# A routing row spread over partitions by a DMA round trip in place of a matmul, with part of its steps one chunk later

## The chip, the core and the metric

The kernel runs on one NeuronCore of a Trainium2 chip. TensorE (PE) multiplies, with its weight loads shown as PEld; VectorE (DVE) and ScalarE (ACT) work on tiles in SBUF and PSUM; GpSimd (POOL) and SyncE (SP) mostly issue DMAs here. Each engine runs its own instruction stream in order, and the streams wait for each other through semaphores. The metric is the device time of one execution in microseconds; lower is better.

## The reference, cut to what matters

`x` has 4 batches of 512 rows by 256 columns, `cond_8` is 4 x 8. Four layers follow, each added to its own input:

```
w, sel = top_k(softmax(cond), 2)          # per batch: two experts and their shares
x = x + sum over the two experts of w * (gelu(x Wg) * (x Wu)) Wd  + the same MLP with shared weights
x = x + MLP1[argmax(cond)](x)             # silu, one expert per batch, with biases
x = x + x (sum_g cond[g] * W2[g] * mask)^T + bias
x = x + x W_base^T + b_base + low-rank part weighted by cond
```

The routing of a batch is thus a row of 13 numbers: two shares, two expert numbers of the first layer, one expert number of the second, and the eight values of `cond`. The expert numbers choose which weights are loaded; the shares and the eight values are multiplied into tiles, so they must stand on all 128 partitions.

## The kernel before, in words

**Tiling.** One batch is 512 columns. The first layer's hidden size is cut into 24 chunks of 128 for each batch: 8 chunks of the shared MLP, 8 of the first expert, 8 of the second. All products are made of three passes (high times high, low times high, high times low) of numbers split into a high and a low part. For chunk i, PE computes gate and up (12 matmuls of 512 columns, lines 991 to 993, into `bank_a` and `bank_b`) and then, one chunk behind, the down product of chunk i-1 (6 matmuls, lines 1009 to 1013, into `out`). `batch(0, ...)` is the first batch, written out; batches 1 to 3 run in a loop, with the other layers' work between the chunks.

**What one chunk asks of the other engines.** ACT applies the activation (line 473), splits the weights for chunk i+2 (`w_hi`, line 465), and makes the high part of the hidden tile (`hid_hi`, line 478). DVE multiplies the hidden tile (`hid`, line 606, or 604 with the expert's share), makes the low part of the weights for chunk i+2 (`w_lo`, line 593), and the low part of the hidden tile (`hid_lo`, line 611). PE's down product of chunk i waits for `hid_hi` and `hid_lo` of chunk i.

**What is inserted between the chunks.** The order of the work is written out by hand: tables such as `PREP_AT`, `X_TURN_AT`, `X_HI_AT` and `X_LO_AT` say after which chunk of the first batch a piece of preparation stands. `x_turn_blocks` (line 807) turns the input of batches 1 to 3, each once its DMA has landed; `later_x_lo` (line 814) makes its low part.

**The routing.** `cond_8` lies on four partitions, one for each batch. DVE finds the maximum and the top two (`route_maximum`, `route_top2`), then the shares and the row `pick` (`route_shares`, lines 870 to 876), a chain of tiny instructions that each wait for the one before. Line 879 lays the four rows on a diagonal (`pick_diag`, 4 x 52), and PE multiplies it by a matrix of ones (line 1197), which puts all four rows on all partitions of the PSUM tile `tail`. After chunk 2 DVE copies from there the expert numbers (`chosen`, line 792), all rows (`picks`, line 795), and the row of batch 0 (`mine`, line 644).

**The loads.** SP issues nearly all loads, in one stream. Weights come in pieces of two chunks (`load_piece`, lines 309 and 312: four DMAs, 768 KB) into three slots of `raw`. In the first batch it issues the input of batch 0 and pieces 0 to 3 (shared weights), then twelve DMAs for the input of batches 1 to 3 (`load_x`, line 343), then waits for `chosen`, reads the expert number into a register, and issues piece 4 (chunks 8 and 9) and the following ones with that expert's weights. POOL issues the weights of the third layer (`early`, line 424) once the input of batch 3 has been turned, because they take its place.

Of the kernel before, what the change touches and what calls it, by code (L numbers as in the profile page):

```python
# [5 lines left out]
F32 = mybir.dt.float32  # L6
# [25 lines left out]
HALF = S // 2  # L32


PREP_AT = {2: "route", 8: "bias"}
PREPS = ["x"] + [PREP_AT[i] for i in sorted(PREP_AT)]
X_TURN_AT = {2: 1, 3: 2, 5: 3}
X_HI_AT = {3: 1, 4: 2, 6: 3}
# [40 lines left out]
    return c if 0 <= c < C1 and not odd else None  # L79


ROUTE_STEPS = 13
A_STEPS = E + 3


# [23 lines left out]
def build(nc, t):  # L109
    ctx = ExitStack()  # L110
    with ctx:
        def sb(name, shape, dt=F32):
            return ctx.enter_context(nc.sbuf_tensor(name, shape, dt))

        def sem(name):
            return ctx.enter_context(nc.semaphore(name))
# [56 lines left out]
                    3: xs[:, :, :].rearrange("p k s -> p (k s)")}  # L173
        turned_w = out_sb[:, :, :].rearrange("p q d -> p (q d)")[:, 0:KIND * P]
        ident = sb("ident", [P, P])
        ones = sb("ones", [B, P])
        logits = sb("logits", [B, E])
        top_l = sb("top_l", [B, 8])
        arg_l = sb("arg_l", [B, 8], U32)
# [10 lines left out]
        wnorm = sb("wnorm", [B, 2])  # L190
        wpart = sb("wpart", [B, 2])
        warm = hid[:, 0, 0:P]
        pick_diag = sb("pick_diag", [B, B, PICK])
        picks = sb("picks", [P, B, PICK])
        chosen = sb("chosen", [1, B * 3], I32)
        y_rows = sb("y_rows", [P, B])
# [3 lines left out]
        spare = sb("spare", [P, 3])  # L200
        mine = sb("mine", [P, PICK])

        bias_dram = nc.dram_tensor("bias_rows", (B, D), F32, kind="Internal").ap()

        bank_a = [ctx.enter_context(nc.psum_tensor(f"bank_a{n}", [P, S], F32)) for n in range(2)]
# [25 lines left out]
        const_dve = sem("const_dve")  # L231
        route_step = sem("route_step")
        exp_done = sem("exp_done")
        chosen_ready = sem("chosen_ready")
        prep_step = sem("prep_step")
        split_hi = sem("split_hi")
# [64 lines left out]
        def _(sp):  # L301
# [57 lines left out]
            load_piece(3, splits_done(0, 1), *shared)  # L359
            for b in range(1, B):  # L360
                load_x(b)
            sp.wait_ge(chosen_ready, 1)
            expert_pieces(0, 0)

# [224 lines left out]
        def _(dve):  # L589
# [197 lines left out]

            def prep(what):
                dve.wait_ge(tail_ready, PREPS.index(what) + 1)
                if what == "route":  # L790
                    sums = tail[:, 0, 0:B * PICK]
                    nc.vector.tensor_copy(chosen[0:1, :].rearrange("p (b n) -> p b n", n=3),
                                          sums[0:1, :].rearrange("p (b n) -> p b n", n=PICK)[:, :, 2:5])\
                        .then_inc(chosen_ready, 1)
                    ins = nc.vector.tensor_copy(picks[:, :, :].rearrange("p b n -> p (b n)"), sums)
                else:
                    dve.wait_ge(rows_moved, 16)
                    nc.vector.tensor_tensor(bias_row[:, :], tail[0:B, 0, 0:D], bias3_b[:, :], ALU.add)\
                        .then_inc(bias_row_ready, 1)
                    dve.wait_ge(l3_hi, 1)  # L800
                    ins = nc.vector.tensor_tensor(a3_lo[:, :], a3, a3_hi[:, :].bitcast(F32), ALU.subtract)
                ins.then_inc(tail_free, 1)

            def x_turn_blocks(b):

# [41 lines left out]
            def step(ins):  # L847
                route_steps[0] += 1
                ins.then_inc(route_step, 1)
                dve.wait_ge(route_step, route_steps[0])  # L850
# [17 lines left out]
            def route_shares():  # L868

                step(nc.vector.reciprocal(wrec[:, :], wsum[:, :]))  # L870
                step(nc.vector.tensor_scalar(wnorm[:, :], top_p[:, 0:2], wrec[:, 0:1], None, ALU.mult))
                step(nc.vector.tensor_scalar(wpart[:, :], wnorm[:, :], SCALE, None, ALU.mult))
                nc.vector.tensor_copy(pick[:, 2:4], arg_p[:, 0:2])
                nc.vector.tensor_copy(pick[:, 4:5], arg_l[:, 0:1])
                nc.vector.tensor_copy(pick[:, 5:PICK], logits[:, :])
                step(nc.vector.scalar_tensor_tensor(pick[:, 0:2], wnorm[:, :], 1.0 - SCALE, wpart[:, :],
                                                    ALU.mult, ALU.add))
                dve.wait_ge(const_pool, 2)
                step(nc.vector.tensor_tensor(pick_diag[:, :, :], pick[:, :].unsqueeze(1).broadcast_to([B, B, PICK]),
                                             ident[0:B, 0:B].unsqueeze(2).broadcast_to([B, B, PICK]), ALU.mult))  # L880
                assert route_steps[0] == ROUTE_STEPS, route_steps

            def batch(b, with_tail):
                for i in range(CH):
                    n = hidden_of(b, i)
                    if i == MLP_CHUNKS:
                        dve.wait_ge(mine_staged, b + 1)
                    m = i // MLP_CHUNKS
                    hidden(b, n, weight=mine[:, m - 1:m] if m else None)
                    if first(b) and i == 0:  # L890
                        first_down_parts(1)
                        hidden_lo(b, n)
                    if i + SPLIT_AHEAD < CH:
                        split(b, i + SPLIT_AHEAD)
                    if not first(b) or i:
                        hidden_lo(b, n)
                    if first(b) and i == 0:
                        route_top2()
                        route_shares()
                    if first(b) and i in PREP_AT:  # L900
                        prep(PREP_AT[i])
                        if PREP_AT[i] == "route":
                            dve.wait_ge(tail_free, PREPS.index("route") + 1)
                            stage_mine(0)
                    if first(b) and i in X_LO_AT:
                        later_x_lo(X_LO_AT[i])
                    if first(b) and i in X_TURN_AT:
                        x_turn_blocks(X_TURN_AT[i])
                    if first(b) and i == L3_TURN_AT:
                        l3_turn_blocks()  # L910
                    if first(b) and i == L3_OPERAND_AT:
                        l3_operand()
                    if first(b) and i == L3_LO_AT:
                        l3_operand_lo()
                    if with_tail:
                        if i == 0:
                            x1(b)
                            weights_split_lo(b - 1, 3, ca_hi, ca_lo, tail[:, 1, :])
                            stage_mine(b)
                            stage_bias1(b)  # L920
                        if i == L1_AFTER:
                            l1_chunks(b, n + 1)
                        if i == X2_AT:
                            x2(b, hidden_of(b, L1_AFTER) + C1)
                        if i == OUT_AT:
                            output(b)
                    if i == C_AT:
                        c3_sum(b)
                        weights_split_lo(b, 1, c3_hi, c3_lo, c3[:, :])
                    if A_FROM <= i <= A_FROM + E + 1:  # L930
                        a2_steps(b, i)
                    if i == A_SPLIT_AT:
                        weights_split_lo(b, 2, a2_hi, a2_lo, a2[:, :])
                    if turned(i) is not None:
                        turn_chunk(b, turned(i))
                    if turned(i - 1) is not None:
                        turn_chunk_lo(b, turned(i - 1))
                    if i == XSUM_AT:
                        x_sum(b)
# [48 lines left out]
        def _(pe):  # L988
# [205 lines left out]
            def prep(what):  # L1194
                use = PREPS.index(what)
                wait(pe, tail_free, use)
                one = lambda out, lhs, rhs: nc.tensor.matmul(out, lhs, rhs, start=True, stop=True)
                if what == "x":
                    for k in range(KD):
                        pe.wait_ge(x0_in[k], 16)  # L1200
                        for q in range(NQ):
                            ins = nc.tensor.transpose(tail[:, k, q * P:(q + 1) * P], x_nat[:, 0, q, k * P:(k + 1) * P],
                                                      ident[:, :])
                        if k == 0:
                            ins.then_inc(x0_turned, 1)
                elif what == "route":
                    pe.wait_ge(route_step, ROUTE_STEPS)
                    ins = one(tail[:, 0, 0:B * PICK], ones[:, :], pick_diag[:, :, :].rearrange("p b n -> p (b n)"))
                else:

                    pe.wait_ge(l3_turn, 3)
                    rows = tail[0:B, 0, 0:D]
                    nc.tensor.matmul(rows, u3_y[:, :], b3_t[:, :], start=True, stop=False)
                    for k in range(KD):
                        ins = nc.tensor.matmul(rows, bias2_m[:, k], base_t[:, k], start=False, stop=k == KD - 1)
                ins.then_inc(tail_ready, 1)
# [69 lines left out]
```

## Time and profile before

| | us |
|---|---|
| median of 3 runs | 495.56 (495.06 to 495.82) |
| the profiled execution's own time | 494.33 |
| its span, first to last instruction | 492.5 |
| PE busy | 486.7 (99%) |
| DVE busy | 346.5 (70%) |
| ACT busy | 249.6 (51%) |
| DMA traffic | 49.71 MB |

PE is busy nearly the whole span at its full granted clock. A share of 99% leaves little to win elsewhere, but it also says that whatever makes PE wait is added to the time. Instructions are shown with a start and a duration; matmuls overlap, so their rate is read from start to start (0.23 us for 512 columns).

### The profile page before, as it was taken

Reading aid. Unit: us, or ns where it says so; the run is one execution under the profiler, and the core shown is the slowest. Engines: PE = TensorE matmul, PEld = TensorE weight load, DVE = VectorE, ACT = ScalarE, POOL = GpSimd, SP = SyncE. Lnnn points to the kernel's source line nnn. Section 1 sums busy time; section 2 is a strip of 40 time slices with the busy share of each in tenths; the row PEclk is TensorE's granted clock in tenths of the full one; section 3 lists DMA queues with packets and bytes.
Section 4 is the critical chain, followed back from the end, with each engine's and each line's share of the span. In section 5 each row is a group of like instructions: output and inputs, shape, how many; then the busy total and the mean of one; then the engine's idle time right before and its main releaser. Section 6 shows DMA issues by size and latency. Waiting matters only on the chain.

```text
span 492.5 us, 7455 instructions
## 1 busy us (share of the span) xinstructions
PE 486.7 (99%) x2284; PEld 406.7 (83%) x2284; DVE 346.5 (70%) x568; ACT 249.6 (51%) x386; POOL 29.8 (6%) x52
## 2 busy tenths in 40 slices
PE   8999999999999999999999999999999999999997
PEld 6787888888888888888888888888888888888897
DVE  4889889857536578985743757997664467898566
ACT  5556545635536354654554544555454454456452
POOL 1922000000000200000000020000000002000000
PEclk9999999999999999999999999999999999999999
DMA  8989882177220432139340232305842024320001
GB/s 233 175 204 290 204 189 65 64 171 148 71 62 0 134 103 85 45 97 193 95 128 0 64 107 74 118 20 155 144 128 64 0 64 125 109 64 0 0 2 44
DMA packets 116004, 49.71 MB, mean 101 GB/s; under 512 B 66504, under 2 KB 114768, under 8 KB 115984
## 3 DMA queue, kind: packets, MB, share of 16 engines
q1 hardware_dynamic: 112960, 44.06, 35.1%
q0 software_dynamic: 2448, 5.15, 3.5%
q10 hardware_dynamic: 576, 0.26, 0.2%
q8 instruction: 10, 0.16, 0.1%
q14 instruction: 10, 0.08, 0.1%
HBM read 47.34 MB, written 2.10 MB: 100 GB/s over the span
## 4 chain that ended last, share of the span: by engine, by line
PE 96%; DVE 1%; ACT 1%; DMA 1%; ACTq 0%; issue 0%; DVEq 0%
PE bank_a L991 10%; PE bank_a L992 10%; PE bank_a L993 10%; PE bank_b L993 10%; PE bank_b L992 10%; PE bank_b L991 10%; PE out L1009 9%; PE out L1013 9%; PE out L1010 9%; PE tail L991 1%; PE tail L993 1%; PE tail L992 1%; PE tail L1013 1%; PE tail L1009 1%; PE tail L1010 1%; DMA raw<-in_L_cond_shared_up 1%
## 5 line engine op out<-in xcount | busy, mean ns | idle before, releaser
L478 ACT ACTIVATE hid_hi<-hid 128x512 fp32r<-128x512 f32 x108 | 68.3, 632 | 108.3 <-DVE hid L604 62.8
L473 ACT ACTIVATE hid<-bank_a 128x512 f32<-128x512 f32 x96 | 57.2, 596 | 80.6 <-PE bank_a L993 80.5
L593 DVE TENSOR_TENSOR w_lo<-raw,w_hi 128x768 fp32r<-128x768 f32 x88 | 83.5, 949 | 1.3 <-ACT w_hi L465 1.3
L611 DVE TENSOR_TENSOR hid_lo<-hid,hid_hi 128x512 fp32r<-128x512 f32 x108 | 74.2, 687 | 14.0 <-ACT hid_hi L478 14.0
L604 DVE SCALAR_TENSOR_TENSOR hid<-bank_b,mine,hid 128x512 f32<-128x512 f32 x64 | 48.1, 751 | 43.3 <-PE bank_b L993 43.3
L465 ACT ACTIVATE w_hi<-raw 128x768 fp32r<-128x768 f32 x88 | 73.7, 838 | 2.6 <-DMA raw<-in_L_cond_skill_down 2.6
L991 PE MATMUL bank_a<-x_hi,w_hi 128*128 (+1 forms) x176 | 68.7, 390 | 0.0
L992 PE MATMUL bank_a<-x_lo,w_hi 128*128 (+1 forms) x176 | 68.6, 390 | 0.0
L993 PE MATMUL bank_a<-x_hi,w_lo 128*128 (+1 forms) x176 | 68.5, 389 | 0.0
L991 PE MATMUL bank_b<-x_hi,w_hi 128*128 (+1 forms) x176 | 68.5, 389 | 0.0
L992 PE MATMUL bank_b<-x_lo,w_hi 128*128 (+1 forms) x176 | 68.5, 389 | 0.0
L993 PE MATMUL bank_b<-x_hi,w_lo 128*128 (+1 forms) x176 | 68.5, 389 | 0.0
L1009 PE MATMUL out<-hid_hi,w_hi 128*128 128x512 f32 x174 | 67.8, 390 | 0.0
L1010 PE MATMUL out<-hid_hi,w_lo 128*128 128x512 f32 x174 | 67.7, 389 | 0.0
L1013 PE MATMUL out<-hid_lo,w_hi 128*128 128x512 f32 x174 | 53.6, 389 | 0.0
L606 DVE TENSOR_TENSOR hid<-bank_b,hid 128x512 f32<-128x512 f32 x32 | 22.0, 686 | 35.6 <-PE bank_b L993 35.1
L991 PEld LDWEIGHTS bank_a<-x_hi,w_hi 128*128 128x128 f32 x176 | 33.1, 188 | 6.9 <-DVE w_lo L593 0.3
L991 PEld LDWEIGHTS bank_b<-x_hi,w_hi 128*128 128x128 f32 x176 | 33.0, 188 | 6.9
L993 PEld LDWEIGHTS bank_a<-x_hi,w_lo 128*128 128x128 f32 x176 | 33.0, 188 | 6.9
L992 PEld LDWEIGHTS bank_b<-x_lo,w_hi 128*128 128x128 f32 x176 | 33.0, 188 | 6.9
L993 PEld LDWEIGHTS bank_b<-x_hi,w_lo 128*128 128x128 f32 x176 | 33.0, 188 | 6.8
L1009 PEld LDWEIGHTS out<-hid_hi,w_hi 128*128 128x128 f32 x174 | 32.7, 188 | 7.2 <-issue 0.4
(242 smaller groups left out, 708.4 us busy)
## 6 DMA issues: line engine op xcount, KB each, us to landing
raw<-in_L_cond_skill_gate SPq DMA_DIRECT2D x32, 256.0 KB, 2.9
raw<-in_L_cond_skill_up SPq DMA_DIRECT2D x32, 256.0 KB, 3.2
raw<-in_L_cond_skill_down SPq DMA_DIRECT2D x64, 128.0 KB, 3.2
raw<-in_L_cond_shared_down SPq DMA_DIRECT2D x26, 128.0 KB, 3.7
raw<-in_L_cond_shared_gate SPq DMA_DIRECT2D x12, 256.0 KB, 3.0
raw<-in_L_cond_shared_up SPq DMA_DIRECT2D x12, 256.0 KB, 3.3
early<-in_L_cond_weight POOLq DMA_DIRECT2D x2, 1024.0 KB, 10.6
raw_gate<-in_L_cond_W_gate SPq DMA_DIRECT2D x16, 128.0 KB, 3.1
```

What stands on the lines that cost most here:

```text
L465: nc.scalar.activation(split_slots(i)[0], raw[:, raw_slot(p), :, (i % 2) * P:(i % 2 + 1) * P], ACT.Copy).then_inc(split_hi, 1)
L473: nc.scalar.activation(hid[:, n % 2], bank_a[n % 2][:, :], func, **kw).then_inc(act_ready, 1)
L478: nc.scalar.activation(hid_hi[:, n % 2], hid[:, n % 2], ACT.Copy).then_inc(hid_hi_ready, 1)
L593: nc.vector.tensor_tensor(lo, raw[:, raw_slot(i // 2), :, (i % 2) * P:(i % 2 + 1) * P], hi.bitcast(F32), ALU.subtract).then_inc(split_lo, 1)
L604: ins = nc.vector.scalar_tensor_tensor(tile, bank, weight, tile, ALU.mult, ALU.mult)
L611: nc.vector.tensor_tensor(hid_lo[:, n % 2], hid[:, n % 2], hid_hi[:, n % 2].bitcast(F32), ALU.subtract).then_inc(hid_lo_ready, 1)
L991: nc.tensor.matmul(out, w_hi_, v_hi, start=start, stop=False)
L992: nc.tensor.matmul(out, w_hi_, v_lo, start=False, stop=False)
L993: return nc.tensor.matmul(out, w_lo_, v_hi, start=False, stop=stop)
L1009: nc.tensor.matmul(banks[:, j, :], hi[:, 4 + j], hid_hi[:, n % 2], start=start, stop=False)
L1010: nc.tensor.matmul(banks[:, j, :], lo[:, 4 + j], hid_hi[:, n % 2], start=False, stop=False)
L1013: ins = nc.tensor.matmul(banks[:, j, :], hi[:, 4 + j], hid_lo[:, n % 2], start=False, stop=stop)
```

## The change

The spread over partitions is done by two DMAs on SP's queue, after the input loads: the first writes `pick` (4 x 13) to a DRAM tensor, SP waits for it, and the second reads it back as one row of 52 numbers for each of the 128 partitions, into `picks`. Line 879's diagonal, the matmul and the copy of `picks` out of PSUM go. DVE's `choose` (the copy to `chosen` and to `mine`) stands after chunk 4 and waits for the second DMA; before, it stood after chunk 2 and waited for PE. The second half of the routing's steps (`route_shares`) stands after chunk 1 in place of chunk 0.

```diff
-PREP_AT = {2: "route", 8: "bias"}
+PREP_AT = {8: "bias"}
+PICK_AT = 4
...
             for b in range(1, B):
                 load_x(b)
+            sp.wait_ge(route_step, ROUTE_STEPS)
+            sp.dma_start(pick_dram, pick[:, :]).then_inc(pick_rows_out, 16)
+            sp.wait_ge(pick_rows_out, 16)
+            sp.dma_start(picks[:, :, :].rearrange("p b n -> p (b n)"),
+                         pick_dram.rearrange("(a b) n -> a (b n)", a=1).broadcast_to([P, B * PICK])).then_inc(picks_in, 16)
             sp.wait_ge(chosen_ready, 1)
             expert_pieces(0, 0)
...
+            def choose():
+
+                dve.wait_ge(picks_in, 16)
+                nc.vector.tensor_copy(chosen[0:1, :].rearrange("p (b n) -> p b n", n=3), picks[0:1, :, 2:5])\
+                    .then_inc(chosen_ready, 1)
+                stage_mine(0)
...
-                dve.wait_ge(const_pool, 2)
-                step(nc.vector.tensor_tensor(pick_diag[:, :, :], pick[:, :].unsqueeze(1).broadcast_to([B, B, PICK]),
-                                             ident[0:B, 0:B].unsqueeze(2).broadcast_to([B, B, PICK]), ALU.mult))
...
                     if first(b) and i == 0:
                         route_top2()
+                    if first(b) and i == 1:
                         route_shares()
                     if first(b) and i in PREP_AT:
                         prep(PREP_AT[i])
-                        if PREP_AT[i] == "route":
-                            dve.wait_ge(tail_free, PREPS.index("route") + 1)
-                            stage_mine(0)
+                    if first(b) and i == PICK_AT:
+                        choose()
...
-                elif what == "route":
-                    pe.wait_ge(route_step, ROUTE_STEPS)
-                    ins = one(tail[:, 0, 0:B * PICK], ones[:, :], pick_diag[:, :, :].rearrange("p b n -> p (b n)"))
```

DVE's stream before, from the last step of `route_top2` (after chunk 0) to the hidden tile of chunk 1:

```order
L866 TENSOR_TENSOR wsum<-top_p 4x1
L870 RECIPROCAL wrec<-wsum 4x1
L871 TENSOR_SCALAR wnorm<-top_p,wrec 4x2
L872 TENSOR_SCALAR wpart<-wnorm 4x2
L873 CAST pick<-arg_p 4x2
L874 CAST pick<-arg_l 4x1
L875 COPY pick<-logits 4x8
L876 SCALAR_TENSOR_TENSOR pick<-wnorm,wpart 4x2
L879 TENSOR_TENSOR pick_diag<-pick,ident 4x52
L606 TENSOR_TENSOR hid<-bank_b,hid 128x512
```

The same place now (line numbers are those of the changed kernel, eight or so higher):

```order
L873 TENSOR_TENSOR wsum<-top_p 4x1
L614 TENSOR_TENSOR hid<-bank_b,hid 128x512
L601 TENSOR_TENSOR w_lo<-raw,w_hi 128x768
L619 TENSOR_TENSOR hid_lo<-hid,hid_hi 128x512
L877 RECIPROCAL wrec<-wsum 4x1
L878 TENSOR_SCALAR wnorm<-top_p,wrec 4x2
L879 TENSOR_SCALAR wpart<-wnorm 4x2
```

The hidden tile of chunk 1 and the two operations behind it now stand ahead of the shares.

DVE's stream before, from the hidden tile of chunk 4 to that of chunk 5:

```order
L606 TENSOR_TENSOR hid<-bank_b,hid 128x512
L593 TENSOR_TENSOR w_lo<-raw,w_hi 128x768
L611 TENSOR_TENSOR hid_lo<-hid,hid_hi 128x512
L814 TENSOR_TENSOR x_lo<-xs,x_hi 128x2x512
L606 TENSOR_TENSOR hid<-bank_b,hid 128x512
```

The same place now:

```order
L614 TENSOR_TENSOR hid<-bank_b,hid 128x512
L601 TENSOR_TENSOR w_lo<-raw,w_hi 128x768
L619 TENSOR_TENSOR hid_lo<-hid,hid_hi 128x512
L807 CAST chosen<-picks 1x12
L652 COPY mine<-picks 128x13
L821 TENSOR_TENSOR x_lo<-xs,x_hi 128x2x512
L614 TENSOR_TENSOR hid<-bank_b,hid 128x512
```

The two small copies, the first of which waits for the second DMA, now stand between chunk 4 and chunk 5; before they stood, with a third copy, after chunk 2.

SP's stream now, from the input loads to piece 4 (before, the two rows with `pick_rows` are not there and the rest is the same):

```order
L346 DMA early<-in_x 32x32x32 x12
L366 DMA pick_rows<-pick 4x13
L368 DMA picks<-pick_rows 128x52
L324 TENSOR_LOAD chosen
L324 ISA x2
L312 ISA
L312 DMA raw<-in_L_cond_skill_gate 128x2x256
```

Both DMAs stand behind the twelve input loads and ahead of the read of the expert number and of piece 4.

## Rows read from the trace of the kernel before

**Rows 1.** The page: PE's busy time, share of the span, instructions.

```profile
PE 486.7 (99%) x2284; PEld 406.7 (83%) x2284; DVE 346.5 (70%) x568; ACT 249.6 (51%) x386; POOL 29.8 (6%) x52
```

**Rows 2.** PE's waits: who waited for whom, total us, times, longest.

```profile
PE out L1249 <- DVE hid L941: 1.3, 1, 1.3
PE out L1009 <- ACT hid_hi L478: 0.5, 1, 0.5
...
```

**Rows 3.** Timeline, chunk 1 (start us, duration us, engine, line, operation [idle before]).

```profile
15.17 0.15 DVE L870 RECIPROCAL wrec<-wsum 4x1 f32<-4x1 f32 x1
...
16.60 0.69 DVE L606 TENSOR_TENSOR hid<-bank_b,hid 128x512 f32<-128x512 f32 x1
16.78 0.39 PE L993 MATMUL bank_b<-x_hi,w_lo 128*128 128x512 f32 x1
17.09 0.42 PE L1197 MATMUL tail<-pick_diag,ones 4*128 4x52 f32 x2
17.33 0.63 ACT L478 ACTIVATE hid_hi<-hid 128x512 fp32r<-128x512 f32 x1 [3.01 <-DVE hid L606]
18.01 0.50 PE L1009 MATMUL out<-hid_hi,res_hi 128*128 128x512 f32 x1 [0.50 <-ACT hid_hi L478]
```

**Rows 4.** Timeline of SP's queue, the last input load and piece 4.

```profile
27.47 1.46 SPq L343 DMA_DIRECT2D early<-in_x  x1
30.23 0.42 SPq L309 DMA_DIRECT2D raw<-in_L_cond_skill_gate  x1
31.26 1.42 SPq L312 DMA_DIRECT2D raw<-in_L_cond_skill_down  x2
```

**Rows 5.** DMA issues: times, KB each, median us to landing.

```profile
early<-in_x SPq DMA_DIRECT2D x1, 128.0 KB, 4.8
raw<-in_L_cond_skill_down SPq DMA_DIRECT2D x64, 128.0 KB, 3.2
out_x<-out_sb SPq DMA_DIRECT2D x2, 256.0 KB, 2.1
bias_rows<-bias_row POOLq DMA_DIRECT2D x1, 4.0 KB, 6.2
bias_all<-bias_rows POOLq DMA_DIRECT2D x1, 512.0 KB, 5.5
```

**Rows 6.** Timeline of DVE: the copies after chunk 2, chunk 4's end, chunk 5.

```profile
20.75 0.15 DVE L792 CAST chosen<-tail 1x12 int32<-1x12 f32 x1
21.05 0.18 DVE L644 COPY mine<-picks 128x13 f32<-128x13 f32 x1
29.91 1.22 DVE L814 TENSOR_TENSOR x_lo<-xs,x_hi 128x1024 fp32r<-128x1024 f32 x1
31.08 0.69 DVE L606 TENSOR_TENSOR hid<-bank_b,hid 128x512 f32<-128x512 f32 x1
```

**Rows 7.** Timeline of ACT: chunk 5, then chunk 6.

```profile
31.81 0.63 ACT L478 ACTIVATE hid_hi<-hid 128x512 fp32r<-128x512 f32 x1 [0.45 <-DVE hid L606]
36.53 0.84 ACT L465 ACTIVATE w_hi<-raw 128x768 fp32r<-128x768 f32 x1 [2.63 <-DMA raw<-in_L_cond_skill_down]
37.28 0.61 ACT L478 ACTIVATE hid_hi<-hid 128x512 fp32r<-128x512 f32 x1
```

**Rows 8.** PE: a stretch (busy us, granted clock), and where two down products start.

```profile
30.00:34.46 4.46, 4.46 (x21) 1.00 0.95 218
34.46 0.39 PE L1009 MATMUL out<-hid_hi,w_hi 128*128 128x512 f32 x1
38.54 0.39 PE L1009 MATMUL out<-hid_hi,w_hi 128*128 128x512 f32 x1
```

**Rows 9.** Later loads: the third layer's issue, piece 6's last DMA, its use.

```profile
36.10 1.77 POOL L424 DMA_DIRECT2D early<-in_L_cond_weight  x2 [9.04 <-DVE xs L807]
raw<-in_L_cond_skill_down SPq DMA_DIRECT2D x1, 128.0 KB, 12.7
51.73 0.84 ACT L465 ACTIVATE w_hi<-raw 128x768 fp32r<-128x768 f32 x1
```

More of the change, by code:

```diff
@@ L79, in turned @@
     return c if 0 <= c < C1 and not odd else None
-ROUTE_STEPS = 13
+ROUTE_STEPS = 12
 A_STEPS = E + 3
@@ L175, in build @@
         ident = sb("ident", [P, P])
-        ones = sb("ones", [B, P])
+        ones = sb("ones", [B, 1])
         logits = sb("logits", [B, E])
@@ L192, in build @@
         warm = hid[:, 0, 0:P]
-        pick_diag = sb("pick_diag", [B, B, PICK])
         picks = sb("picks", [P, B, PICK])
@@ L201, in build @@
         mine = sb("mine", [P, PICK])
+        pick_dram = nc.dram_tensor("pick_rows", (B, PICK), F32, kind="Internal").ap()
         bias_dram = nc.dram_tensor("bias_rows", (B, D), F32, kind="Internal").ap()
@@ L233, in build @@
         exp_done = sem("exp_done")
+        pick_rows_out = sem("pick_rows_out")
+        picks_in = sem("picks_in")
         chosen_ready = sem("chosen_ready")
@@ L789, in prep @@
                 dve.wait_ge(tail_ready, PREPS.index(what) + 1)
[L790 to L802, printed above, removed]
+                dve.wait_ge(rows_moved, 16)
+                nc.vector.tensor_tensor(bias_row[:, :], tail[0:B, 0, 0:D], bias3_b[:, :], ALU.add)\
+                    .then_inc(bias_row_ready, 1)
+                dve.wait_ge(l3_hi, 1)
+                nc.vector.tensor_tensor(a3_lo[:, :], a3, a3_hi[:, :].bitcast(F32), ALU.subtract).then_inc(tail_free, 1)
+            def choose():
[3 more added lines that the diff above has]
+                stage_mine(0)
             def x_turn_blocks(b):
@@ L1196, in prep @@
                 wait(pe, tail_free, use)
-                one = lambda out, lhs, rhs: nc.tensor.matmul(out, lhs, rhs, start=True, stop=True)
                 if what == "x":
```

## The prediction

> **What bounds the kernel now.** I read the page first: PE is busy for 486.7 of 492.5 us [rows 1]. The reader is to see that PE's stream is the time, and that another engine matters only where PE waits for it. The list of PE's waits comes next: apart from the wait for the first tile at the very start, the longest is 0.5 us, once, for `hid_hi` [rows 2]. So a change outside PE can win at most that kind of wait; what it can lose is open, and depends on how late a hidden tile may come. Then I read the timelines around the two places that the change touches (chunk 1, and chunks 4 to 6 of the first batch) on PE, DVE, ACT and SP's queue. DMA landings are worked out as issue plus time to landing [rows 5].
>
> **Part 1: the shares move one chunk later, the matmul goes.** Before, the shares and the diagonal occupy DVE from 15.17 to 16.60, and only then is the hidden tile of chunk 1 made; `hid_hi` starts at 17.33 and PE's down product at 18.01 [rows 3]. PE's gate and up of chunk 2 would let it go on at 16.78 + 0.23 = 17.01; the tiny matmul at 17.09 lies inside this wait, so removing it alone is worth nothing. With the shares gone from there, the tile is 16.60 - 15.17 = 1.43 us earlier, `hid_hi` too (ready at about 16.5), and PE goes on at 17.0: PE is 1.0 us earlier. The shares, now after chunk 1, delay the tile of chunk 2 no further than before, since DVE entered that chunk earlier by the same time, and they are ready before 20 us. PE's gain here: 1.0 us.
>
> **Part 2: when the row reaches all partitions.** Nothing in part 1 moves SP. Its last input load is issued at 27.47 and takes 1.46, so SP comes to the new DMAs at 28.93 [rows 4]; the row to be written has been ready long before. The trace has no such DMA, so each of the two trips is bounded. Below: the shortest landing of a DMA on this queue is 2.1 us (the output store) [rows 5]. Above: the bias rows take 6.2 to be written to DRAM and 5.5 to be spread over partitions, both on POOL's queue, and the second is 512 KB [rows 5]. The write is queued while the last input load is still moving: that one lands at 27.47 + 4.8 = 32.27 [rows 4, 5]. I take it that the write lands just behind it, at 32.6 (a trip of 3.7 us), and that the second, with an empty queue and 128 short rows, takes a value near the lower end, 2.2 us plus 0.1 for SP to wake. The row is there at T = 34.9. With both trips at 2.1, T would be 33.2; with both at the bias rows' times, 28.93 + 6.2 + 5.5 + 0.1 = 40.7.
>
> The queue is where the Trainium skill bears on this. The row shows an input load with 3.3 us still to go when SP reaches the write. The skill ("DMA: Bandwidth & Descriptors", section on how a DMA is split and in which order it completes) says that each DMA engine takes the descriptors of a ring in order, and that its completion mark comes only after that engine's earlier writes. By that the write cannot report before the input load's share on the same engines; without it the first trip would be 2.1 and the whole sum 1.6 us less.
>
> **Part 3: who waits for T.** DVE's two copies now stand after chunk 4. DVE gets there at 29.91 [rows 6]: its way up to there is set by the landings of the inputs of batches 1 and 2, which don't move. It then stands still until T, some 5.0 us. Behind the waiting copy are queued, on DVE: `mine`, the low part of batch 1's input, and then the hidden tile of chunk 5, for which ACT and through it PE wait. From T: the two copies 0.3 (20.75 to 21.05 plus most of the 0.18, [rows 6]), `x_lo` 31.08 - 29.91 = 1.17 [rows 6], hidden tile to `hid_hi` 31.81 - 31.08 = 0.73, `hid_hi` 0.63 [rows 7], 0.05 for PE to wake (17.33 + 0.63 to 18.01, [rows 3]). PE's down product of chunk 5 starts at T + 2.88 = 37.8. Before it started at 34.46 [rows 8], and would now be ready at 33.46 by part 1. PE stands for 4.3 us. Because T doesn't hang on PE, the 1.0 us of part 1 only makes this wait longer: it is given back entirely.
>
> **Part 4: the expert's first weights are late too.** SP waits for `chosen`, 0.15 after T [rows 6], and then needs 30.23 - 28.93 = 1.30 us until the first DMA of piece 4 [rows 4]. Before, it got there at 28.93 with `chosen` long done; now at T + 0.15. The four DMAs are issued within 1.9 us, and the last lands 3.2 after its issue, the median of all of them [rows 5]: T + 0.15 + 1.30 + 1.9 + 3.2 = T + 6.55 = 41.45. In the trace of before this took 36.5 - 30.2 = 6.3 us instead of 5.1, behind the input loads [rows 4, 7]; that is the upper end, 1.2 more. ACT already waited 2.63 us for this piece [rows 7], without harm to PE. In ACT's stream `hid_hi` of chunk 6 stands behind that split: from the landing, 37.28 + 0.61 - 36.5 = 1.4 us, and 0.05 to wake PE. So PE's down product of chunk 6 can start at T + 8.0 = 42.9. PE itself would be there at T + 2.88 + 4.08 = T + 6.96 (the distance of the two down products, 38.54 - 34.46, [rows 8]). It waits another 1.0 us. Before, this product started at 38.54 [rows 8]: PE is now 42.9 - 38.54 = 4.4 us late.
>
> **Part 5: behind it.** From there PE is paced as before. The weights of the third layer are issued by POOL when batch 3's input is turned [rows 9], which stands behind the wait on DVE and so shifts by some 5.5 us, with the copying of these 2 MB; piece 6, which lands with them at 37.41 + 12.7 = 50.1 and is split at 51.73 [rows 9], had 1.6 us of reserve and keeps 0.5. I cost that at nothing. The loops of batches 1 to 3 and the end have the same work, all behind PE. The removed operations (diagonal, matmul, one copy) are under a half us in all, in places where PE waits anyway.
>
> **Sum.** -1.0 (part 1) + 4.3 (the stand at chunk 5, of which 1.0 is that gain) + 1.0 (piece 4) = +4.3 to +4.4 us. The profiled execution took 494.33, so 498.7 by it; the median of the runs before stands 1.2 above it, at 495.56, and with it the forecast is **500.0 us**. What a measurement of this kernel can tell from no change is about 0.2%, or 1 us.
>
> **The rivals.**
> - *The write is not held by the input loads* (chance 0.12). For it: piece 4's first DMA lands 3 us after its issue although the inputs were still landing when it was issued. Against: nothing else so short was queued there. T = 33.2, down product of chunk 6 at 41.2: +2.7 us, 498.3.
> - *PE's clock falls while it stands* (0.12). The granted clock is 1.00 in the stretch read here, at which PE is never idle [rows 8]; the trace has no inner wait of PE as long as 4.3 us, and so none that shows what it does to the clock. At the lower of the two levels, 1.2 GHz in place of 2.4, the 4.08 us of work between the two waits takes 8.16; the 1.0 us of waiting for piece 4 absorbs a part, so up to +3.1 on top: 503.1. The Trainium skill ("TensorE: Matmul & The Clock Gate", part 1) says that an idle TensorE is throttled to half its clock and must be busy again before that ends. I hold it for less likely than not because the stand is short and the wait behind it covers part.
> - *Both trips are long*, as for the bias rows (0.07). T from 37 to 40.7, +6.5 to +10: 502 to 505.8. Against: those went through POOL's queue, during heavier traffic.
> - *The later loads lose their reserve* (0.04): piece 6 or the third layer's weights arrive after their use, another 0.5 to 1.5 us: 501.
> - *The other side: the round trip is hidden and only part 1 is left* (0.03): 494.6 at best. The point that decides it is T. The place in DVE's stream is at 29.91, and PE's product of chunk 6 is not late if T + 8.0 is at most 38.54, so T at most 30.5. SP reaches the write at 28.93; both trips would have to take 1.6 us together, where the shortest single one in the trace is 2.1. That leaves it hardly a chance; it needs an error in my reading of SP's stream.
> - The forecast itself, T between 33.8 and 36.3 and the landing of piece 4 within its bounds: 0.62, 498.9 to 501.8.
>
> **Range and chances.** The low end takes the short trips with a somewhat quicker read of the expert number (0.5 us less): 497.8. The high end takes in the fallen clock and the shorter half of the long trips: 503.6. Faster by more than 0.2%: 0.02; within: 0.02; slower: 0.96, since every case but the last lies above 496.6.
>
> **What would show it.** In the new profile: the matmul of line 1197 gone and no wait of PE for `hid_hi` near 17; SP's first new DMA issued at 28.9 to 29.1; DVE idle from about 29.9 to 34.9 ahead of the cast to `chosen`, released by the DMA to `picks`; PE idle about 4 us ahead of the down product at 37.8, released by `hid_hi`; the first DMA of piece 4 at about 36.4 in place of 30.23; a shorter second wait of PE near 42; the granted clock still 1.00 through all of it; and from 43 on a stream like the old one, 4.4 us later. The prediction is wrong if T is below 31 or above 37, if SP issues the write before the input loads are through, if the clock falls, or if new waits of PE appear beyond 50 us.

## The result and the profile after

The changed kernel is slower: 500.12 us median (499.30 to 501.77, 5 runs) against 495.82 (495.06 to 496.35, 5 runs) of the kernel before beside it, ratio 1.0103 with a 95% interval of 1.0087 to 1.0119. Timed again beside the later experiments it had 500.48 against 494.62, ratio 1.0119 (1.0095 to 1.0144). The forecast was 500.0.

The profiled execution took 499.60, its span is 498.0 (494.33 and 492.5 before). Its page, first the busy times, which answer [rows 1], then the chain of waits by engine:

```profile
PE 488.7 (98%) x2282; PEld 407.2 (82%) x2282; DVE 345.6 (69%) x566; ACT 249.6 (50%) x386; POOL 29.8 (6%) x52
...
PE 91%; SPq 4%; DMA 3%; DVE 1%; ACT 1%; issue 0%; ACTq 0%; DVEq 0%
```

The instructions have hardly changed. What is new is that SP's queue and DMAs hold 7% of the chain, where the page before has 1% for DMAs and SP's queue not at all. The list of PE's waits, against [rows 2]:

```profile
PE out L1013 <- ACT hid_hi L486: 3.3, 3, 1.8
PE out L1249 <- DVE hid L945: 1.3, 1, 1.3
```

Where there was one wait of 0.5 us for `hid_hi`, there are three with 3.3 us together. (The wait of 1.3 us is the one for the first tile, at the very start, in both.) The page's share of PE says 98% in place of 99% and would let nobody see this. The timeline of PE at the three waits (start, duration, engine, line, operation [idle before]), and between them the last matmul ahead of the third, against [rows 8]:

```profile
31.42 0.50 PE L1013 MATMUL out<-hid_hi,w_hi 128*128 128x512 f32 x1 [1.79 <-ACT hid_hi L486]
38.43 0.50 PE L1013 MATMUL out<-hid_hi,w_hi 128*128 128x512 f32 x1 [1.00 <-ACT hid_hi L486]
...
42.46 0.39 PE L997 MATMUL bank_b<-x_hi,w_lo 128*128 128x512 f32 x1
43.33 0.50 PE L1013 MATMUL out<-hid_hi,w_hi 128*128 128x512 f32 x1 [0.48 <-ACT hid_hi L486]
```

The down products of chunks 4, 5 and 6 start at 31.42, 38.43 and 43.33; the last two were at 34.46 and 38.54. PE is 4.0 us late at chunk 5 and 4.8 at chunk 6. The timeline of DVE and SP's queue shows why, against [rows 4, 6, 3]:

```profile
15.26 0.69 DVE L614 TENSOR_TENSOR hid<-bank_b,hid 128x512 f32<-128x512 f32 x1
28.89 1.25 DVE L814 STREAM_TRANSPOSE out_sb<-early 128x1024 f32<-128x1024 f32 x1 [2.88 <-DMA early<-in_x]
35.75 0.16 DVE L807 CAST chosen<-picks 1x12 int32<-1x12 f32 x1 [3.58 <-DMA picks<-pick_rows]
...
30.44 0.61 SPq L366 DMA_DIRECT2D pick_rows<-pick  x1
32.89 0.36 SPq L368 DMA_DIRECT2D picks<-pick_rows  x1
36.94 0.41 SPq L312 DMA_DIRECT2D raw<-in_L_cond_skill_gate  x1
```

The hidden tile of chunk 1 is made at 15.26 in place of 16.60, so part 1 came as forecast (the product of chunk 1 starts at 17.11). SP reaches the write at 30.44, the read at 32.89, the row is there at T = 35.75, and DVE has stood 3.58 us for it. Piece 4 begins at 36.94 in place of 30.23.

PE between the waits (length of the stretch, busy us, instructions, granted clock, DMA share, GB/s):

```profile
29.60:31.40 1.80, 0.03 (x1) 1.00 1.10 184
32.31:35.72 3.41, 3.41 (x10) 0.50 0.04 8
31.40:38.40 7.00, 6.00 (x18) 0.76 0.16 27
```

PE idles from 29.6 to 31.4, and in the following stretch (the third line) the granted clock is 0.76 on average: within it, from 32.31 to 35.72, it is 0.50, that is 1.2 GHz in place of 2.4. In this execution that costs nothing, as PE would have waited for chunk 5 anyway. In others it does, as the experiments show.

### The profile page after: what moved, and what is told of

Its sections match the earlier page's. It is cut to its first block, busy times and chain, and to the rows that moved or that the text cites. A ratio compares the mean times of both kernels' runs of the same rounds, so it can differ in the third digit from the quotient of the medians.

```text
span 498.0 us, 7446 instructions
## 1 busy us (share of the span) xinstructions
PE 488.7 (98%) x2282; PEld 407.2 (82%) x2282; DVE 345.6 (69%) x566; ACT 249.6 (50%) x386; POOL 29.8 (6%) x52
## 4 chain that ended last, share of the span: by engine, by line
PE 91%; SPq 4%; DMA 3%; DVE 1%; ACT 1%; issue 0%; ACTq 0%; DVEq 0%
PE bank_a L995 10%; PE bank_a L996 10%; PE bank_a L997 9%; PE bank_b L995 9%; PE bank_b L996 9%; PE bank_b L997 9%; PE out L1013 8%; PE out L1017 8%; PE out L1014 8%; SPq L346 3%; PE tail L995 1%; PE tail L997 1%; PE tail L996 1%; PE tail L1014 1%; PE tail L1013 1%; PE tail L1017 1%
## 5 line engine op out<-in xcount | busy, mean ns | idle before, releaser
L1013 PEld LDWEIGHTS out<-hid_hi,w_hi 128*128 128x128 f32 x174 | 32.7, 188 | 11.9 <-ACT hid_hi L486 4.8
L996 PEld LDWEIGHTS bank_a<-x_lo,w_hi 128*128 128x128 f32 x176 | 33.4, 190 | 6.7
```

The costliest lines, as they stand in the source:

```text
L996: nc.tensor.matmul(out, w_hi_, v_lo, start=False, stop=False)
L1013: nc.tensor.matmul(banks[:, j, :], hi[:, 4 + j], hid_hi[:, n % 2], start=start, stop=False)
```

## The experiments

Their times are medians of 4 to 12 runs. The kernel before had 494.65 (23 runs) beside the runs with the shares back, only the shares moved, the trip on ACT and the copies after chunk 5; 494.62 (11 runs) beside the changed kernel timed again, the held weights, the fixed expert and the filled stands; and 495.14 (29 runs) beside the last four. Each profile is of one execution. The measure that turned out to be the useful one is taken from the profiles: the time from T (start of the cast to `chosen`) to the start of chunk 6's down product. It leaves out how late T itself is, which scatters between executions.

| kernel | T | chunk 6's product | distance |
|---|---|---|---|
| changed | 35.75 | 43.33 | 7.6 |
| changed, timed again | 35.13 | 42.74 | 7.6 |
| shares back after chunk 0 | 34.90 | 44.68 | 9.8 |
| copies after chunk 5 (PE waits for piece 4) | 36.67 | 46.50 | 9.8 |
| the same, third layer's weights held | 35.46 | 42.86 | 7.4 |
| first expert fixed | 36.87 | 46.34 | 9.5 |
| PE's stands filled | 35.12 | 42.24 | 7.1 |
| filled, and first expert fixed | 37.25 | 44.27 | 7.0 |

**The changed kernel again.** 

> The changed kernel itself, to be timed beside the other three on the same chip, where the kernel before has shown 494.65. Expected: 499 to 500, 4.3 to 5.3 us over the kernel before, with DVE idle 3 to 5 us ahead of the copy to chosen and PE's down product of chunk 6 at 42.5 to 43.5.

500.48, with T at 35.13 and chunk 6's product at 42.74. The single runs with their mean granted clock: 499.05 (0.999), 499.44 (1.000), 500.82 (0.997), 500.13 (0.997), 501.94 (0.997), 501.90 (0.993). The two at full clock are the shortest, so the clock goes with part of the time's scatter. In the profiled one PE stood 0.95 us ahead of chunk 4's product and 2.91 ahead of chunk 5's, in one piece, and the granted clock stayed at 1.00 through it:

```profile
37.81 0.50 PE L1013 MATMUL out<-hid_hi,w_hi 128*128 128x512 f32 x1 [2.91 <-ACT hid_hi L486]
```

**Shares back after chunk 0.** What part 1 won is undone, the round trip stays.

```diff
                         route_top2()
-                    if first(b) and i == 1:
                         route_shares()
```

> The changed kernel with the shares' steps back after chunk 0 (DVE's order there as before); the round trip stays. Theory (the arrival T of the row at the 128 partitions sets PE's clock from chunk 5 on, and the 1.0 us won at chunk 1 only lengthens PE's later wait): the same as the changed kernel within 0.5 us, 500.1, while PE's wait for hid_hi of 1.0 us near 17 is back and the one ahead of chunk 5's down product is shorter by as much. Rival (the 1.0 us is kept): 501.1, 1.0 us slower than the changed kernel.

500.55 (499.22 to 501.06): the same as the changed kernel within the scatter. The 1.0 us is won at chunk 1 and not kept, as PE then waits for T. The wait at chunk 1 is back (0.63 us). But this profile shows something else: PE's two down products of chunks 5 and 6, and the stretch between them:

```profile
37.58 0.80 PE L1012 MATMUL out<-hid_hi,w_hi 128*128 128x512 f32 x1 [3.22 <-ACT hid_hi L486]
...
44.68 0.39 PE L1012 MATMUL out<-hid_hi,w_hi 128*128 128x512 f32 x1
...
37.58:44.68 7.10, 7.10 (x19) 0.57 0.89 255
```

After one unbroken stand of 3.22 us the clock is at its lower level for most of the stretch (0.57 on average), and the work that takes 4.08 us [rows 8] takes 7.10. The clock had fallen before PE began again (0.90 on average from 34.30 to 37.58). There is no wait for piece 4 left ahead of 44.68.

**Only the shares moved, no round trip.** The kernel before with this edit:

```diff
-PREP_AT = {2: "route", 8: "bias"}
+PREP_AT = {3: "route", 8: "bias"}
...
                         route_top2()
-                        route_shares()
+                    if first(b) and i == 1:
+                        route_shares()
```

> The kernel before with only the shares' steps moved behind chunk 1; the matmul and its copies stay and move from chunk 2 to chunk 3. Theory: no round trip, so no long waits; PE is 1.0 us earlier from chunk 1 on, but piece 4 (issued when SP is through with the input loads, about 29 to 30.5) lets PE start chunk 6's down product at 37.9 at the earliest, so 0.6 us of it is kept: 495.2, and nothing where the input loads run as late as in the changed kernel's trace (batch 2's input at 28.9 in place of 26.7): 495.8. Rival (the loss of the change lies in the moved steps, not in the round trip): 499 or more.

494.76 (493.70 to 499.56, 12 runs), ratio 1.0008 (0.9988 to 1.0029). In its profile PE has no wait but those at the start. The loss of the change is not in the moved steps; their gain isn't measurable either.

**The round trip on ACT's queue.** The two DMAs are issued by ACT, after chunks 2 and 3:

```diff
-            sp.wait_ge(route_step, ROUTE_STEPS)
-            sp.dma_start(pick_dram, pick[:, :]).then_inc(pick_rows_out, 16)
...
+                    if first(b) and i == 2:
+                        act.wait_ge(route_step, ROUTE_STEPS)
+                        act.dma_start(pick_dram, pick[:, :]).then_inc(pick_rows_out, 16)
+                    if first(b) and i == 3:
+                        act.wait_ge(pick_rows_out, 16)
+                        act.dma_start(picks ...)
```

> The changed kernel with the same two DMAs issued by ACT on its own queue: the write after chunk 2's hid_hi (about 20), the read after chunk 3's (about 25). Theory (the loss comes from the trip's place behind twelve input loads in SP's stream, not from the trip itself): the row arrives near 28 to 29, DVE doesn't stand at its copies after chunk 4, piece 4 is issued 31 to 32 in place of 36.9; 495.5 to 497. Rival (two small DMAs are long wherever they are issued, or ACT's issuing delays the hidden tiles): 499 or more, with DVE idle ahead of the copies or PE waiting at chunks 2 to 4.

495.73 (494.30 to 496.69, 12 runs), ratio 1.0010 (0.9997 to 1.0023): no measurable loss, and by the interval at most 0.23%, or 1.1 us. The read takes longer than on SP's queue, 4.1 us from issue to landing against 2.8, and hurts nobody, because it starts at 25.2:

```profile
25.16 0.36 ACTq L554 DMA_DIRECT2D picks<-pick_rows  x1
picks<-pick_rows ACTq DMA_DIRECT2D x1, 26.0 KB, 4.1
```

The row is there at 29.3, and DVE comes to its copy only at 32.6, as it has stood 2.77 us for batch 2's input; PE waits 1.69 us at chunk 4 behind the same input. Piece 4 is issued at 33.74, and no wait of PE follows from that. So a routing row can be spread by a DMA round trip here at no measurable price. The price is the place in SP's stream, behind the twelve input loads.

**The copies after chunk 5.** `PICK_AT = 5`, nothing else.

> The changed kernel with the two copies (and their wait) after chunk 5 in place of chunk 4. Theory of two chained waits: chunk 5's down product is no longer late, but piece 4 is issued at the same time as in the changed kernel (T + 1.2), lands near 41.9, and sets chunk 6's down product to 43.3 again: the same time within 0.5 us, 500.1, unless the granted clock falls in the one long stand of PE of 5 to 6 us (then up to 1.7 us more, 501.8). Rival (DVE's stand ahead of chunk 5 is the cost, and piece 4 adds only its own 0.5 us): 3 to 3.5 us less than the changed kernel, 496.6 to 497.1.

504.04 (502.46 to 505.12), ratio 1.0175 (1.0153 to 1.0196). The rival is out: with DVE's stand away from chunk 5 nothing is won. But the theory missed as well: 3.5 us worse than the changed kernel (500.48). Its issues between 37.8 and 40.2 (the four DMAs of piece 4, with median us to landing), the split that waits for them, and POOL's issue of the third layer's weights:

```profile
raw<-in_L_cond_skill_gate SPq DMA_DIRECT2D x1, 256.0 KB, 2.8
raw<-in_L_cond_skill_up SPq DMA_DIRECT2D x1, 256.0 KB, 3.0
raw<-in_L_cond_skill_down SPq DMA_DIRECT2D x2, 128.0 KB, 4.2
...
45.08 0.84 ACT L473 ACTIVATE w_hi<-raw 128x768 fp32r<-128x768 f32 x1 [10.83 <-DMA raw<-in_L_cond_skill_down]
...
39.76 1.77 POOL L432 DMA_DIRECT2D early<-in_L_cond_weight  x2 [12.82 <-DVE xs L814]
```

The changed kernel's `skill_down` pair of piece 4 takes 3.1. From first issue to split it is 7.2 us here and 5.0 there. DVE, no longer standing, turns batch 3's input early; that lets POOL issue 2 MB at 39.76, 1.9 us behind the start of piece 4 (at 37.87), where in the changed kernel it is 5.1 us behind. The wait on DVE had also kept this transfer away.

**The same, with the third layer's weights held.** POOL waits for the split of chunk 8 too:

```diff
             pool.wait_ge(x_turn, B - 1)
+            pool.wait_ge(split_lo, splits_done(0, 8))
```

> The kernel with the two copies after chunk 5 (504.0 us), and POOL now also holds back the third layer's 2 MB until piece 4 has been split. In the run without the hold POOL issued them 1.9 us behind piece 4's first DMA (5.1 in the changed kernel, where DVE's stand delays them) and the last DMA of piece 4 landed 3.0 us behind the third. Theory (that collision is what made the later place of the copies slower): piece 4 lands 5 us after its first issue again, chunk 6's down product starts near 43.5 to 44.5, and the time falls by 2.5 to 3.5 us to 501 or 501.5, of which 1 us or so over the changed kernel is the clock that falls in the one long stand. Rival (piece 4 is slow for another reason, or the held weights are then late themselves): 503.5 to 505.

501.66 (499.89 to 503.13): 2.4 us less, and piece 4 is split at 41.45 in its profile, 4.8 us after its first issue at 36.66. In the profiles T to chunk 6's product falls from 9.8 to 7.4. The collision is what made the later place worse. The rest over the changed kernel (1.2 us) is within the scatter.

**The first expert fixed.** Pieces 4 to 7 are those of expert 0 and don't wait for the choice. The kernel leaves the choice out of these loads, so the output of batch 0 is that of another expert:

```diff
-                e = sp.value_load(chosen[0:1, bass.ds(b * 3 + n, 1)], min_val=0, max_val=E - 1)
+                e = 0 if isinstance(b, int) and n == 0 else sp.value_load(chosen[0:1, bass.ds(b * 3 + n, 1)], min_val=0, max_val=E - 1)
...
-            sp.wait_ge(chosen_ready, 1)
             expert_pieces(0, 0)
+            sp.wait_ge(chosen_ready, 1)
```

> The changed kernel in which the four pieces of the first expert in batch 0 are taken from expert 0 for certain, so that SP issues piece 4 right behind the second routing DMA and waits for the choice only behind them (this leaves the choice out of those loads; the output of batch 0 is that of another expert). Theory (two waits in a chain, DVE's stand first, piece 4 on top): DVE's stand and the late down product of chunk 5 stay, piece 4 is issued 2.5 to 3.5 us earlier relative to T and no longer holds up chunk 6: PE's wait there is gone, 0.9 to 1.2 us less than the changed kernel on the same chip (about 499 where that is 500.1). Rival A (piece 4 alone sets the loss): 3 us or more less. Rival B (piece 4 adds nothing): no difference.

501.46 (500.67 to 502.72), not less, so the theory's 0.9 to 1.2 us less didn't come. Piece 4 is issued at 34.07, and no wait is left ahead of chunk 6; still its product starts 9.5 us after T. The stretch behind the one stand of 3.5 us:

```profile
39.55 0.80 PE L1013 MATMUL out<-hid_hi,w_hi 128*128 128x512 f32 x1 [3.50 <-ACT hid_hi L486]
...
39.55:46.30 6.75, 6.75 (x18) 0.59 0.85 238
```

Again the lower clock. That run couldn't tell what piece 4 costs, which is why the next two were made.

**PE's stands filled.** Matmuls that nobody reads stand ahead of the down products of chunks 4 and 5:

```diff
+FILL = {5: 7, 6: 12}
...
+                    if first(b) and i in FILL:
+                        for _ in range(FILL[i]):
+                            nc.tensor.matmul(tail[:, 1, :], res_hi[:, 1, 0], x_hi[:, 0, 0:S], start=True, stop=True)
```

> The changed kernel with matmuls that nobody reads (7 and 12 of 512 columns, into an unused PSUM tile) ahead of the down products of chunks 4 and 5, where PE stands idle. In the changed kernel's runs the mean granted clock was 0.997, a stretch of 3.4 us at the lower level, from 32.3 to 35.7 in the profiled one. Theory (the fallen clock lies inside time in which PE would wait for the row anyway): the clock stays at 1.00 and the time stays within 0.5 us of the changed kernel on the same chip. Rival (the clock costs): 1.2 to 1.7 us less. It also shows whether the wait or the clock made the profiled run with the shares back at chunk 0 (6.8 us at the lower level) slower.

499.23 (498.06 to 501.32), mean clock 0.999 or 1.000 in all six runs; the changed kernel beside it had 500.48. The medians differ by 1.25, as the rival said, but the ranges overlap and so do the intervals of the ratios to the kernel before (1.0067 to 1.0121, and 1.0095 to 1.0144): the times alone don't show it. The distances of the table say more. With the shares back, where the clock is down behind one stand, it is 9.8, against 7.6 in the changed kernel; with the fixed expert it is 9.5, against 7.0 with the stands filled as well. So in executions in which the clock is down behind the stand it costs 2.2 to 2.5 us, in others, like the changed kernel's first profile, where it was down ahead of T, nothing.

**Filled, and the first expert fixed.** Both edits.

> The changed kernel with the matmuls that nobody reads in PE's stands (clock kept at 1.00) and with the first expert's pieces taken from expert 0 for certain and issued right behind the second routing DMA (the choice is left out of those loads). It separates piece 4's own share, which the fallen clock hid in the run with the fixed expert alone. Theory (piece 4 costs what PE still waits for after chunk 5, some 0.5 us): down product of chunk 6 at T + 7.0 in place of T + 7.1 to 7.6; 0 to 0.5 us below the filled kernel. Rival (piece 4 is a cost of 1 us as forecast): 1.0 us below it.

499.67 (499.02 to 500.25) against 499.23: no difference. In the profiles the distance is 7.0 against 7.1, but the filled kernel's profile had a quicker piece 4: it was split at 40.82, which is T + 5.7, where both profiles of the changed kernel have T + 6.2 (the split in the filled kernel, then in the changed one's first profile, below). Against their 7.6 the 7.0 without the wait for the choice leaves 0.6 us as piece 4's own share at full clock (PE's wait there is 0.48 and 0.55), not the 1.0 forecast; in the medians it doesn't show.

```profile
40.82 0.85 ACT L474 ACTIVATE w_hi<-raw 128x768 fp32r<-128x768 f32 x1 [2.58 <-DMA raw<-in_L_cond_skill_down]
```

```profile
41.91 0.84 ACT L473 ACTIVATE w_hi<-raw 128x768 fp32r<-128x768 f32 x1 [3.05 <-DMA raw<-in_L_cond_skill_down]
```

**Three attempts to keep part 1's gain.** All start from the kernel with only the shares moved. In the first, piece 4 is issued ahead of batch 3's input:

```diff
-            for b in range(1, B):
-                load_x(b)
+            load_x(1)
+            load_x(2)
             sp.wait_ge(chosen_ready, 1)
-            expert_pieces(0, 0)
+            expert_pieces(0, 0, {1: lambda: load_x(3)})
```

> The kernel before with the shares' steps behind chunk 1 and the matmul after chunk 3, and piece 4 now issued ahead of batch 3's input loads. Theory (of the 1.0 us won at chunk 1, piece 4 takes back 0.4 and a late landing of batch 2's input, after about 26.8, takes the rest by holding up chunk 4): piece 4 is 3 us earlier and out of the way, but the input loads still decide in most runs: 0 to 1 us below the kernel before, about 494.3 where that is 494.6. Rival (piece 4 alone was the limit): a full 1.0 us below in all runs.

In the second, batch 2's input is turned one chunk later (`X_TURN_AT = {2: 1, 4: 2, 5: 3}`, its high and low parts one chunk later too):

> The kernel before with the shares' steps behind chunk 1, the matmul after chunk 3, and batch 2's input turned after chunk 4 in place of chunk 3, so that its landing (26.4 to 29.3 in the traces so far) is waited for only where it has long come. Theory: the scatter of 2 to 3 us between runs shrinks, and the median is 0.4 to 0.8 us below the kernel before: 494.0. Rival (the scatter comes from the start of the program and not from that input): no change against the kernel with the shares moved alone.

The third has both:

> Both of these: piece 4 ahead of batch 3's input, and batch 2's input turned one chunk later. Theory: all of the 1.0 us at chunk 1 is kept, 493.6 where the kernel before is at 494.6. Rival (batch 3's input and with it the third layer's weights now come too late, DVE waits at its turning or at its first use): 495 or more, with DVE waits on the input or on the third layer's weights at 35 or at 51.

495.23 (ratio 1.0008, 0.9991 to 1.0024), 496.27 (1.0023, 1.0002 to 1.0045) and 495.33 (1.0002, 0.9990 to 1.0015). None beats the kernel before, and none of the three gains came. Two profiles show input loads in the way. In the first PE waits 1.24 us at chunk 4, behind batch 2's input; in the third 3.20 at chunk 6, behind batch 3's, for which DVE stood 5.46. That profile is of the longest of its twelve runs (498.69), so it tells how a long one comes about and not what the median is made of:

```profile
31.26 0.50 PE L1010 MATMUL out<-hid_hi,w_hi 128*128 128x512 f32 x1 [1.24 <-ACT hid_hi L478]
```

```profile
38.92 1.25 DVE L807 STREAM_TRANSPOSE xs<-early 128x1024 f32<-128x1024 f32 x1 [5.46 <-DMA early<-in_x]
...
41.46 0.50 PE L1010 MATMUL out<-hid_hi,w_hi 128*128 128x512 f32 x1 [3.20 <-ACT hid_hi L478]
```

The scatter didn't shrink in the second (493.77 to 499.09), so that expectation was wrong. In its profile piece 4 is split at 37.99, after a wait of 3.44, and PE waits 0.56 us behind it at chunk 6; whether that is what takes the gain in the other runs isn't shown.

## Why the prediction came out as it did

- **Part 1, right.** 15.26 in place of 16.60, PE's product of chunk 1 at 17.11 for the forecast 17.0. That it is given back is what the run with the shares put back says (500.55 against 500.48), to within its scatter.
- **Part 2, the mechanism right, the sizes off, partly against each other.** SP came to the write at 30.44, not at 28.93: the twelve input loads took 15.7 us to issue, and over all profiles with the trip on SP's queue 13.7 to 17.3. The sentence that the landings of the inputs of batches 1 and 2 "don't move" was wrong in the same way: batch 2's input was turned from 26.4 to 29.8 over these profiles, with the same loads ahead of it. The write let SP go on after 2.45 us, not 3.7; as its end hangs on the last input load, the read was issued at 32.89, only 0.3 later than the 32.6 at which the write was to land. The read took 2.8 from issue to landing, not 2.2. Together T = 35.75 for 34.9.
- **The queue holds the write, shown by the issues.** In three of the profiles SP reached the write early (28.0 to 28.6); the read behind it could be issued 3.8 to 4.7 us later (32.1 to 32.7). In the others it reached it at 30.3 to 31.9, and the read followed after 2.0 to 2.6 (32.3 to 34.1). In six of the eight the read is issued within 0.25 us of the landing of the last input load (28.36 + 4.3 = 32.7 in the changed kernel's), in the other two 0.4 and 1.2 us ahead of it. Arriving early won next to nothing, and the rival that the write isn't held, T = 33.2, is out: the earliest T is 34.9. The Trainium skill ("DMA: Bandwidth & Descriptors", on queues, rings and completion order) says that a DMA's completion mark lands only after every earlier write of the same DMA engine; these times agree. Part of the hold is already in the issue: it takes SP 1.9 to 2.0 us in the three early ones and 0.6 to 0.7 in the others. In the kernel with the shares put back:

```profile
28.30 1.99 SPq L366 DMA_DIRECT2D pick_rows<-pick  x1
32.09 0.36 SPq L368 DMA_DIRECT2D picks<-pick_rows  x1
```

- **Part 3, right in kind.** T to chunk 5's product: 38.43 - 35.75 = 2.68 for 2.88. The stand of PE was not one of 4.3 us but two, 1.8 at chunk 4 and 1.0 at chunk 5, because batch 2's input came late and the clock was down between them. In the second profile they were 0.95 and 2.91, at full clock.
- **Part 4, the term mis-sized.** T + 7.6 in place of T + 8.0. The read of the expert number and piece 4 were a little quicker (36.94 - 35.75 = 1.19 for 1.45; split at 41.91, 4.97 after the first issue, for 5.1), and PE's wait was 0.48 for 1.0.
- **Part 5, nearly.** PE is 4.8 us late at chunk 6, 5.1 at chunk 7, and 5.5 over the span. The 0.7 us after chunk 6 were costed at nothing; PE had no named wait there, so the rival of the later loads is out, and which of the 0.7 is scatter of one execution isn't settled.
- **The sum, its closeness partly luck.** By its own execution the forecast was 498.7 and 499.60 was measured, 5.3 us more than before in place of 4.4. The median of 500.12 is so close to 500.0 because the offset between profiled run and median, taken as 1.2, is 0.5 now and makes up for most of those 0.9. Median against median the change costs 4.3 us in the first timing and 5.9 in the second, and the two intervals reach from 4.3 to 7.1 us; the forecast of 4.4 stands at their low end.
- **The rival of the clock was given too little.** The prediction called itself wrong "if the clock falls", and it fell: every one of the first five runs had a mean clock of 0.996 or 0.997, and later single runs from 0.993 to 1.000. "Less likely than not", 0.12, was too low. Its price was an upper bound of 3.1 us, and that held: nothing where the fallen clock lies ahead of T, 2.2 to 2.5 us where it lies behind it. Over the runs it may be about 1.2, which isn't clear of the scatter. The Trainium skill's rule ("TensorE: Matmul & The Clock Gate", part 1), that an idle TensorE falls to half its clock, was borne out in kind (0.50 from 32.31 to 35.72 in the changed kernel).

## What to carry to other kernels

A small DMA on a queue that has just taken large ones is not small: the write of 208 bytes here held SP for 2.0 to 4.7 us, mostly until the last input load had landed, and everything queued behind its wait, on the issuing engine and on the engine that consumes it, moved with it. Put such a trip on another engine's queue and earlier, as the run on ACT's queue did, or keep the broadcast on an engine that is next in the chain anyway. Where an engine's wait is removed or moved, ask also which transfers it had been holding apart; and where a gain ends in a wait for something that comes at its own time, it is not a gain.

## What the runs showed of the hardware

The granted clock went down in an execution in which PE had idled only 1.8 us in one piece (29.6 to 31.4) and had begun to work again, and stayed up behind a later idle of 1.0. In another execution of the same kernel it stayed up through an unbroken idle of 2.91 us. Behind unbroken stands of 3.2 and 3.5 us it was down for most of the following 7 us, with 0.57 and 0.59 on average; so the length of the idle time alone doesn't tell which executions see it fall. In both timings of the changed kernel it varied between executions of the same program. A DMA of 128 rows of 208 bytes from DRAM took 2.8 to 3.2 us from issue to landing on SP's queue, and 4.1 on ACT's while input loads were moving.
